# Mixing four heads together once a tile, with the scores of every other pair between two turns

**Profile.** How to read it: one execution, slowest core, us unless ns; L and a number is a source line. 1 busy time by engine, 2 the same in 40 slices (tenths; PEclk the granted TensorE clock), 3 DMA queues, 4 the chain that set the end, 5 groups by cost and what they waited for, 6 DMA issues and landing times.

```text
span 1253.2 us, 21390 instructions
## 1 busy us (share of the span) xinstructions
PE 1117.5 (89%) x7736; PEld 962.9 (77%) x7736; DVE 559.2 (45%) x1745; ACT 415.4 (33%) x983; POOL 220.9 (18%) x197
## 2 busy tenths in 40 slices
PE   9999898989989999786799999687769988999995
PEld 9898575766789999665689999565558767888884
DVE  8998562534643001448640002337763245422223
ACT  1001472644533433148224442156631100122220
POOL 2000400000022000435130003245532210300003
PEclk9999999999989999889979999766657989899998
DMA  6000000000028998100068995000001000777772
GB/s 183 1 1 1 34 2 5 29 0 9 2 84 291 325 312 293 42 17 2 1 232 316 315 329 157 1 1 1 2 17 57 12 1 1 248 244 273 250 276 75
DMA packets 40984, 139.07 MB, mean 111 GB/s; under 512 B 9465, under 2 KB 24057, under 8 KB 29907
## 3 DMA queue, kind: packets, MB, share of 16 engines
q1 hardware_dynamic: 31744, 124.28, 28.2%
q0 software_dynamic: 9168, 13.83, 3.9%
HBM read 125.42 MB, written 12.61 MB: 110 GB/s over the span
## 4 chain that ended last, share of the span: by engine, by line
PE 74%; DVE 13%; POOL 3%; ACT 3%; DMA 3%; issue 3%; POOLq 0%; SPq 0%; DVEq 0%; ACTq 0%
PE PS L905 16%; PE PS L926 12%; PE PS L696 8%; PE PS L660 6%; PE PS L637 6%; PE PS L645 5%; PE PS L710 5%; PE PS L686 3%; POOL VS L536 3%; PE PS L761 2%; DMA slot_results<-row_space 2%; DVE WA L1386 2%; PE PS L853 1%; PE PS L815 1%; PE PS L949 1%
## 5 line engine op out<-in xcount | busy, mean ns | idle before, releaser
L905 PE MATMUL PS<-XB,WA 128*128 128x128 f32 (+1 forms) x1904 | 238.5, 284 | 3.3 <-ACT XB L1171 1.3
L905 PEld LDWEIGHTS PS<-XB,WA 128*128 128x128 f32 (+1 forms) x1904 | 229.5, 191 | 14.9 <-issue 8.0
L926 PE MATMUL PS<-WB,HT 128*128 128x256 f32 x748 | 173.5, 382 | 0.0
L926 PEld LDWEIGHTS PS<-WB,HT 128*128 128x128 f32 x748 | 136.7, 190 | 21.6 <-issue 5.8
L696 PE MATMUL PS<-ident,WB 125*125 125x125 f32 x600 | 112.9, 328 | 38.0 <-DVE WA L1386 22.8
L645 PE MATMUL PS<-ident 128*128 128x128 f32 x1018 | 133.1, 295 | 5.3 <-POOL ident L481 2.2
L645 PEld LDWEIGHTS PS<-ident 128*128 128x128 f32 x1018 | 129.8, 210 | 7.3 <-issue 2.2
L696 PEld LDWEIGHTS PS<-ident,WB 125*125 125x125 f32 x600 | 89.9, 222 | 58.4 <-issue 54.0
L1186 ACT ACTIVATE HT<-PS,WA 128x128 f32<-128x128 f32 x272 | 85.2, 365 | 145.4 <-PE PS L905 145.4
L1683 DVE COPY row_space<-PS 128x256 f32<-128x256 f32 x45 | 19.1, 425 | 239.2 <-PE PS L926 238.0
L1096 ACT ACTIVATE WB<-WB,nmx 125x625 f32<-125x625 f32 x120 | 97.5, 812 | 79.1 <-DVE nmx L1380 44.3
(11 more groups left out here) (313 smaller groups left out, 1286.4 us busy)
## 6 DMA issues: line engine op xcount, KB each, us to landing
WB<-in_l_w SPq DMA_DIRECT2D x34, 1024.0 KB
WA<-in_l_w SPq DMA_DIRECT2D x17, 1364.0 KB, 6.1
WA<-in_l_w SPq DMA_DIRECT2D x17, 1030.0 KB, 5.5
WA<-in_l_w SPq DMA_DIRECT2D x17, 1028.0 KB, 5.1
WB<-in_l_w SPq DMA_DIRECT2D x17, 640.0 KB
slot_results<-row_space SPq DMA_DIRECT2D x45, 128.0 KB, 5.4
row_space<-slot_rows SPq DMA_DIRECT2D x42, 128.0 KB, 2.1
slot_rows<-KT SPq DMA_DIRECT2D x1, 2176.0 KB, 22.9
```

What stands on the lines that cost most here:

```text
L905: last = pe.matmul(HB[j % 2][0:w, k * SLOTS:(k + 1) * SLOTS], WA[s][:, f * n1 + at:f * n1 + at + w], XB[:, s, f, :], start=(f == 0), stop= ...
L926: last = pe.matmul(YB[:, 0:D], HT[0:w, m, 0:SLOTS], WB[s][0:w, m * D:(m + 1) * D], start=(m == 0), stop=(m == len(hid) - 1))
```

**Starting point.**

| what | value |
|---|---|
| time, median of 3 runs | 1249.34 us (1247.47 to 1253.48) |
| the profiled execution: time, span | 1255.08 us, 1253.2 us |
| TensorE matmul busy | 1117.5 us (89%) |
| VectorE busy | 559.2 us (45%) |
| ScalarE busy | 415.4 us (33%) |
| share of the chain that ended last: TensorE | 74% |
| in it: turns L696, scores L686, mixing L710 | 8%, 3%, 5% |
| stretch of the second layer of the first block, 213 to 265 us: TensorE matmul busy | 48.22 of 52.00 us |
| mean granted TensorE clock in that stretch | 1.00 |

**Computes.**

```python
# first block: three layers
score = jnp.einsum('ehd,ehd->eh', q[dst], k[src]) / np.sqrt(Dh)
ex = jnp.exp(score - segment_max(score, dst)[dst])
alpha = ex / segment_sum(ex, dst)[dst]
out = segment_sum(alpha[:, :, None] * v[src], dst).reshape(N, H * Dh) + x @ Ws + bs
# second graph layer: the scores are sums of a source and a target term
e = jax.nn.leaky_relu(es[src] + ed[dst], SLOPE)
...
out = segment_sum(alpha[:, :, None] * z[src], dst)
```

**Modification.** The kept turns of four units now share a buffer (two buffers as before, of four units instead of two). In the first block, an odd pair is scores, turn, both mixings of a tile, turn; an even pair from the third on is turn, scores, mix turn, turn. In the second graph layer the two mixings of a tile stand together after every fourth turn. With eight heads all stays as it was. ScalarE's copy waits for both mixings of the tile whose buffer it takes.

```diff
+                held = 4
 
                 def mix(g):
...
                             last = pe.matmul(YT[t % 2][j * dh:(j + 1) * dh, c, :], VS[:, s, h * dh:(h + 1) * dh],
-                                             turned_probs(g * per + j, per)[:, s, :], start=(s == 0), stop=(s == T - 1))
+                                             turned_probs(g * per + j, held)[:, s, :], start=(s == 0), stop=(s == T - 1))
...
                 if scored:
                     for p in range(units // 2 + 3):
-                        if p < units // 2:
+                        if p < units // 2 and (p < 2 or p % 2 == 1):
                             score_pair(p)
 
                         keep_warm(PS[:, 4, 256:384], 12 if p == 0 else 4 if p == 1 else 0)
                         if 1 <= p <= units // 2:
                             turn_probs(2 * p - 2)
+                        if 2 <= p < units // 2 and p % 2 == 0:
+                            score_pair(p)
                         if p >= 4 and p % 2 == 0:
                             turn_mix((p - 4) // 2)
-                        if 2 <= p <= units // 2 + 1:
+                        if 3 <= p <= units // 2 + 1 and p % 2 == 1:
+                            mix(p - 3)
                             mix(p - 2)
                         if 1 <= p <= units // 2:
                             turn_probs(2 * p - 1)
...
-                    if k >= 1 and k % per == 0:
+                    if heads == 8 and k >= 1 and k % per == 0:
+                        mix(k // per - 1)
+                    if heads == 4 and k >= 1 and k % heads == 0:
+                        mix(k // per - 2)
                         mix(k // per - 1)
...
-                    if k >= 2 * per:
-                        act.wait_ge(mixed, 2 * tbase + (k // per - 1))
-                    act.activation(turned_probs(k, per), G5[0:R, 0:T, 0:R], ACT.Copy).then_inc(probT, 1)
+                    if k >= 8:
+                        act.wait_ge(mixed, 2 * tbase + (2 * (k // 4 - 1) if heads == 4 else k // 4 - 1))
+                    act.activation(turned_probs(k, 4), G5[0:R, 0:T, 0:R], ACT.Copy).then_inc(probT, 1)
```

**After the run.** The edit cost 2.1% of the run time.

The changed kernel takes 1277.84 us (median of 4 runs, 1273.6 to 1282.52) where the kernel before takes 1251.41 us over its 4 runs of that measurement: a ratio of 1.0214, with a 95% interval from 1.0165 to 1.0263. It is slower, by 26.4 us of the medians; whether by more or by less than 2% the interval leaves open. The profiled execution took 1273.6 us with a span of 1271.7 us.

The account below looks back on a forecast made before the run. It took TensorE to set the pace in the first attention's three layers; two new waits, 1.9 us a tile over four settled tiles a layer, add 23 us to 1248 us: 1271 us, range 1259 to 1279.

Parts of the forecast that it names:

- TensorE sets the pace in the first block: Three layers of the first attention: scores, turns and mixings fill TensorE without gap, 8.15 us per settled tile.
- new waits add in full: First attention's settled tiles: no matmul is removed, only order changes, so two new TensorE waits each add their whole length.
- two turns side by side: Odd pair's last turn beside even pair's first, sharing one PSUM buffer: TensorE idles 0.87 us a tile for ScalarE's copy.
- the second wait: Even pair's first turn after its scores: about 3.6 us of TensorE work against a 4.6 us chain, 1.0 us idle.
- longer buffers and unbroken mixings: Strongest way to the other side: eight held turns and unbroken mixings buy back both waits, 1248 us; within 0.5%: chance 0.05.
- the sum: First attention: 1.9 us a tile, over four settled tiles a layer and three layers, 23 us.
- The chain over ScalarE: Even scores to their first turn: mask 1.55, exponential after 1.23, its run 0.81, earlier copy 0.69, hand-offs 0.3; 4.6 us.
- The second graph layer, for which I counted nothing: Second graph layer: TensorE waits for others there, so two mixings together were counted as no change.

**Why the prediction was right, and where it was not.**

I forecast 1271 us, which was 23 us on a base of 1248 us (the runs before had a median of 1249.34 us), in a range from 1259 to 1279. The kernel took 1277.84 us, 26.4 us over the 1251.41 us of the kernel before: inside the range, near its end.

**Right: TensorE sets the pace in the first block, and new waits add in full.** Before, a settled tile, from the scores of one even pair to those of the next, took 8.15 us with scores, turns and mixings end to end. After, it took 10.23 us, with the same matmuls. The 2.08 us more are 0.87 us of idle time between two turns and 1.2 us of waits inside the scores. The three layers grew by 26.0 us in the traces (145.6 to 171.6), which is nearly the whole of the 26.4 us.

**Right: two turns side by side cost one copy.** Both use one PSUM buffer, so the second waits for ScalarE's copy of the first. I took 0.87 us from the end of a layer in the trace before; the trace after shows 0.87 us in every settled tile.

**Wrong: the cause of the second wait.** I put 1.0 us a tile down to ScalarE: the first turn of an even pair was to wait for a copy that stands behind an exponential that comes late. On the way to that turn I counted the next scores, those of the odd pair, at their plain 1.33 us, and this step failed: they took 2.46 us, with 1.2 us of waits for VectorE. That 1.2 is near my 1.0 was luck, as the cause was another. The scores of an odd pair begin 2.41 us after those of the even pair, and VectorE needs 3.48 us to have read both units of that pair out of PSUM. The odd scores write the same banks, so they wait, and all that stands behind them in TensorE's order waits too. ScalarE's copy, the wait that I had counted on, was done at 179.52 us, before the turn at 180.25. With the copy put ahead of the exponential, it ran 1.08 us sooner and the turn after the scores began at the same time, 180.25 us, in a tile of the same 10.23 us. With one of the two mixings put ahead of the odd scores, their waits for VectorE fell from 17.1 to 4.5 us over the execution and the tile from 10.23 to 9.16 us. The distance between the two pairs of scores sets the wait: at 2.41 us the second took 1.13 us more than its 1.33, at 3.45 us (one mixing between) 0.10 more, and at 3.64 us (the score move alone, on the kernel before) nothing more. My sum followed the scores to the turn that reads their result, and not to the next scores that overwrite them, which is the shorter distance.

The Trainium skill, TensorE: Matmul & The Clock Gate, Part 3 ("The mechanism"), says that matmuls start and end strictly in program order. The trace agrees: the turn and the two mixings behind the blocked scores began only behind them, at 180.25 and 180.99 us, though the copy that the turn needs was done at 179.52.

**Right: longer buffers and unbroken mixings do not buy the waits back.** I had named them as the way to an unchanged time. With the scores of every pair put back ahead of its turns, and mixings and buffers left as changed, the kernel took 1259.74 us, and its tile 8.69 us, no shorter than before; the 0.54 us over 8.15 are met by one wait of 0.65 us, between two turns that only the short mix turn parts. This wait does come from the mixings having left the even pair, so gathering them is itself a cost, 9.8 us (1259.74 against 1249.94). With the score move alone on the kernel before, it took 1264.95 us, or 1.0128 times as long, 15.0 us more.

**Too small: the sum.** I counted 1.9 us for four tiles in each of three layers, 23 us. The tile lost 2.08 us, 8.3 us a layer; the layers lost 9.1, 8.2 and 8.7 us, of which the first and third ran at a granted clock of 0.97 in place of 1.00. The chain over ScalarE, for which I had counted 4.6 us with an estimated 0.3 for hand-offs, came to the copy's end after 4.07 us (175.45 to 179.52). The second graph layer, for which I counted nothing, went from 73.8 to 74.7 us.

The main cause, then: the scores of the even pairs were moved between two turns, which put turn beside turn (0.87 us) and scores too close to the next scores (1.2 us), 2.08 us in each settled tile of 8.15 us on the engine that sets the pace. The mixings, gathered in the odd pairs, were missing as filling in the even ones: the score move alone, with a mixing left in each pair, cost 9.26 - 8.15 = 1.11 us a tile and 15.0 us in all; the gathering alone 0.54 and 9.8; both together 2.08 and 26.4. The 0.87 us come with the score move alone; the 1.2 us appear only where both are done.

**What to carry to other kernels.**

When an in-order engine sets the pace and is full, measure for each buffer the distance from writing it to writing it again, and compare it with the chain of the engine that reads it; here 3.48 us were needed between two pairs of scores, and 1.69 us between two turns (183.28 to 184.97). Long independent work, like a mixing, is worth most between two users of one buffer; gathering it in one place takes the filling from another. Follow a result both to its reader and to the next writer of its place.

**What was not expected of the hardware.**

A wait in the middle of a group of matmuls does not show in the group's merged row: the row of the odd scores says 2.46 us with no releaser, and the 0.84 us wait stands at the loading of weights (PEld) at 178.99 and in the view of the line. TensorE's busy time rose with it, from 43.76 to 47.83 us in the second layer, at the same clock and with no matmul added. No single matmul became longer: the 36 score matmuls of 512 columns in that stretch have a mean of 640 ns in both kernels. But these 36, 23.0 us if laid end to end, were covered in 10.1 us before and took 14.6 us after: they overlapped in the kernel before, and they overlap less where the second unit's must wait. A busy time can rise because work that ran side by side now runs one behind the other.
